# Graph attention with output projections in row halves: the bias addition on GpSimd moved two steps up

**Profiler page.** The page is one execution under the profiler, slowest core; times in us unless marked ns, Lnnn a source line. Parts: engine busy times, 40 slices in busy tenths (PEclk is TensorE's granted clock), DMA queues, the critical chain, the costliest instruction groups (busy, mean ns, idle before and its releaser), DMA issues. The chain is left out here.

```text
span 3876.3 us, 89817 instructions
## 1 busy us (share of the span) xinstructions
PE 3728.2 (96%) x34816; PEld 2616.2 (67%) x34816; DVE 2548.3 (66%) x5124; ACT 2245.2 (58%) x3735; POOL 1470.7 (38%) x1286
## 2 busy tenths in 40 slices
PE   7999999999999999999999999999999999999998
PEld 6888888888875666666666666666666666666665
DVE  5343433434338777777777777777777777777775
ACT  3232222322227677776777777677777767777774
POOL 0000000000014555555555555555555555555554
PEclk9999999999999999999999999999999999999999
DMA  6544545445465555555555555555555555555552
GB/s 233 195 184 168 194 167 195 184 171 194 168 189 139 147 157 145 153 148 150 151 148 156 145 153 149 150 152 147 155 145 153 148 150 152 147 155 145 153 149 90
DMA packets 295039, 618.09 MB, mean 159 GB/s; under 512 B 29200, under 2 KB 61968, under 8 KB 294672
## 3 DMA queue, kind: packets, MB, share of 16 engines
q1 hardware_dynamic: 294672, 613.01, 52.6%
HBM read 411.57 MB, written 201.33 MB: 158 GB/s over the span
## 5 line engine op out<-in xcount | busy, mean ns | idle before, releaser
L611 POOL TENSOR_SCALAR probs<-probs,recip 128x1024 f32<-128x1024 f32 x1024 | 1153.9, 1127 | 2382.1 <-DVE recip L706 2382.1
L700 DVE CUSTOM_DVE_ANT_0 probs<-s_ps,mask 128x1024 f32<-128x1024 f32 x1024 | 1245.6, 1216 | 59.3 <-PE s_ps L764 59.3
L645 ACT ACTIVATE probs<-probs,low 128x1024 f32<-128x1024 f32 x1024 | 1182.5, 1155 | 132.6 <-DVE low L700 132.6
L794 PE MATMUL y_ps<-pT,v_sb 128*64 128x512 f32 x4096 | 964.8, 602 | 98.5 <-ACT pT L651 96.6
L711 DVE COPY pT<-t_ps 128x512 f32<-128x512 f32 x1024 | 697.6, 681 | 431.2 <-PE t_ps L778 431.0
L778 PEld LDWEIGHTS t_ps<-ident,probs 64*128 64x128 f32 x16384 | 645.0, 138 | 403.8 <-issue 321.3
L651 ACT COPY pT<-t_ps 128x512 f32<-128x512 f32 x1024 | 601.2, 587 | 503.0 <-PE t_ps L778 492.8
L778 PE MATMUL t_ps<-ident,probs 64*128 64x64 f32 x16384 | 696.7, 224 | 10.8 <-DVE pT L711 10.7
L764 PE MATMUL s_ps<-k_hl,q_hh 64*128 64x512 f32 x4096 | 686.0, 411 | 5.4 <-PEq L94 4.2
L794 PEld LDWEIGHTS y_ps<-pT,v_sb 128*64 128x64 f32 x4096 | 278.6, 136 | 483.0 <-issue 465.5
L363 DVE SCALAR_TENSOR_TENSOR lo_out<-qk_ps,bqk,hi_out 128x1024 fp32r<-128x1024 f32 x128 | 164.3, 1284 | 434.7 <-ACT hi_out L274 434.7
(11 more groups left out here) (70 smaller groups left out, 4124.5 us busy)
## 6 DMA issues: line engine op xcount, KB each, us to landing
k_hl<-qk_scratch SPq DMA_DIRECT2D x512, 256.0 KB, 4.2
qk_scratch<-hi_out SPq DMA_DIRECT2D x128, 512.0 KB, 2.6
qk_scratch<-lo_out SPq DMA_DIRECT2D x128, 512.0 KB, 2.6
q_hh<-qk_scratch SPq DMA_DIRECT2D x256, 256.0 KB, 4.0
q_ll<-qk_scratch SPq DMA_DIRECT2D x256, 256.0 KB, 4.2
v_sb<-v_scratch SPq DMA_DIRECT2D x128, 512.0 KB, 5.0
v_scratch<-v_out SPq DMA_DIRECT2D x64, 512.0 KB, 2.9
xy<-in_x SPq DMA_DIRECT2D x128, 256.0 KB, 2.7
```

The lines of the kernel that those rows point to most:

```text
L611: nc.gpsimd.tensor_scalar(probs[:, j, :], probs[:, j, :], recip[:, j:j + 1], 1.0, ALU.mult, ALU.mult).then_inc(normed, 1)
L645: nc.scalar.activation(probs[:, j, :], probs[:, j, :], ACT.Exp, bias=low[:, j:j + 1], scale=-1.0, accum_out=total[:, j:j + 1]).then_inc(ex ...
L700: nc.vector.tensor_tensor_reduce(probs[:, j, :], s_ps[k % 2][:, :], mask[:, qt, :], 1.0, 3.0e38, ALU.add, ALU.min, low[:, j:j + 1]).then_i ...
L794: mm = pe.matmul(o_ps[rows, :], v_sb[:, slot, t, rows], pT[:, slot, hd, t, :], start=(t == 0), stop=(t == T - 1))
```

**Old kernel.**

- time, median of 3 (lowest, highest): 3878.92 us (3875.04, 3879.86)
- profiled execution: time, span: 3878.09 us, 3876.3 us
- TensorE busy (matmul): 3728.2 us, 96% of the span
- VectorE busy: 2548.3 us, 66%
- ScalarE busy: 2245.2 us, 58%
- GpSimd busy: 1470.7 us, 38%
- granted TensorE clock, mean: 0.998

**Task.**

```python
h = jnp.maximum(_layernorm(x, axis=-1), 0.0)
q = (h @ Wq + bq).reshape(b, n, H, HD)        # k, v in the same way
scores = jnp.einsum('bqhd,bkhd->bhqk', q, k) / jnp.sqrt(jnp.float32(HD))
scores = scores + (1.0 - adj)[None, None, :, :] * -1000000000.0
attn = jax.nn.softmax(scores, axis=-1)
out = jnp.einsum('bhqk,bkhd->bqhd', attn, v).reshape(b, n, d)
x = x + (out @ Wo + bo)
```

**Modification.** The bias addition of each output projection inside the batches stands two steps earlier in GpSimd's program: ahead of the scaling of row k0 - 2, where it stood behind the scaling of row k0 - 1 (k0 is the projection's step). Nothing else moves; what each engine computes and waits for stays the same, and the additions of the last six projections (in flush) keep their place.

```diff
@@ attend_stage, the program of gpsimd, batch @@
                         add_y(b - back, t)
                     if not first or k >= 1:
                         norm(b, k - 1)
-                    for back, t in outs(k, first):
+                    for back, t in outs(k, first, -2):
                         add_bo(b - back, t)
```

**Effect.** New time over old: 0.973, so faster.

The kernel after the change takes 3772.82 us (median; 3771.38 to 3774.84) beside 3877.49 us for the kernel before (3875.04 to 3879.86): a ratio of 0.973, 95% interval 0.9714 to 0.9747, or 104.7 us less (four executions of each).

What follows compares the result with a forecast made beforehand. The prediction took TensorE, busy 96% of the span, to bound the attention stage. Removing 0.80 us in about 121 projections gives 97 us; less a few us for new waits, 92 us gained, from 3878 to 3787 us, range 3775 to 3815.

Steps and rivals of the forecast that it cites:

- Which wait sets the end: Attention: TensorE's 91.7 us wait in 115 times ahead of line 794's weighing; VectorE waits 124.0 us for GpSimd's bias addition.
- The releaser: TensorE's weighing after a projection: it waits for VectorE's count y_half_added, not ScalarE's pT copy, which the row names.
- Room on GpSimd: GpSimd, ahead of the scaling started at 2505.11: 1.83 us idle, so the 1.30 us addition fits and delays no scaling.
- When VectorE's addition would end: VectorE, one projection: addition from 2508.34 to 2509.03, TensorE released at 2509.28, some 0.2 us before the transposes end.
- The size of the stall: TensorE ahead of the weighing: the wait of 0.80 us falls away in about 121 projections, 97 us.
- The deduction for new waits: TensorE: a few us left for replacement waits, copies or score tiles now ending last; 92 us gained.
- The other side: VectorE's copies and mask pass set the period, TensorE waits elsewhere, time stays 3878 us; within 0.2% given 0.05.

**Why the prediction had the mechanism right and the size too small.**

**The main cause.** In the kernel before, TensorE lost about 0.86 us after each of 122 output projections inside the batches, because the next weighing of values waited for VectorE's addition of one half of y, and that addition waited for GpSimd's addition of the bias. The change puts GpSimd's addition early enough, TensorE's stall goes, and 104.7 us with it (3877.49 to 3772.82 us). With the bias addition left in its old place and only the weighing's wait for VectorE's addition taken away, the kernel took 3772.22 us, the same gain. With the bias addition early but VectorE's addition made late by a mask pass, it took 3915.85 us (one run).

**Which wait sets the end: right.** The prediction put the gain on TensorE's idle time ahead of the weighing, not on VectorE's 124 us of waiting for GpSimd. The kernel before with the weighing's wait for VectorE's addition taken out shows the two apart: VectorE still waited 123.3 us, and TensorE's stall was gone. Idle time of VectorE was worth nothing except through the count that it made late.

**The releaser: right, against the profile's row.** The row of before named ScalarE's pT copy (the copy of one transposed half to SBUF) as what ended the stall, and the prediction held against it that the count of copies which the weighing needs had already been needed by the transposes before it. In one projection of the kernel before, the copy

```profile
2509.62 0.59 ACT L651 COPY pT<-t_ps 128x512 f32<-128x512 f32 x1 [0.21 <-PE t_ps L778]
```

ended at 2510.21, VectorE's addition at 2510.10, and the weighing started at 2510.35; the copy only happened to be last. After the change the weighing starts before that copy does (2502.10 and 2502.24). With VectorE's addition made later, the weighing's row names the addition, with 133.4 us. The Trainium skill's page "Perfetto Trace Analysis", section "Optimization Strategy", says to find what a gap waits on by identifying its semaphores and the instructions that will update them, and that checking the source for the dataflow may make sense; the runs here agree, since the row alone pointed at an engine that the kernel without the weighing's wait for VectorE (3772.22 us) clears.

**Room on GpSimd: right.** The 1.30 us of the addition was to fit into 1.83 us of idle time ahead of a scaling. After the change 0.57 us of idle time are left there, and no scaling is late. The place isn't delicate: one step up instead of two gives 3772.27 us.

**When VectorE's addition would end: right.** It was to follow its copy at once and to release TensorE some 0.2 us before the transposes were through. After the change it starts as the copy ends, ends at 2501.55, and TensorE starts the weighing at 2502.10 with no wait shown; with the 0.24 us from VectorE's end to TensorE's start that was measured with VectorE's addition made late, when TensorE did wait for it, the spare time is 0.3 us.

**The size of the stall: too small, the first of two steps that missed.** The prediction took 0.80 us for a projection from the idle time in the trace and multiplied it by 121, for 97 us. The stall measured 0.86 us: a unit of eight steps went from 21.19 to 20.33 us, and from the start of the transposes to the weighing it went from 1.45 to 0.58 us. Over 122 projections that is 105 us, 8 us more than the prediction's product. The idle time understates the stall because the transposes' recorded time overlaps with what follows them: it is 0.65 to 0.66 us, and without a stall the weighing starts 0.58 us after their start. So about 0.07 us of each stall stood in the trace as busy time. Over the whole execution TensorE's busy time fell by 6.9 us (3728.2 to 3721.3 us) although it does the same work, and its idle time by 96.3 us (148.1 to 51.8 us), together the 103.2 us between the two profiled spans (3876.3 and 3773.1 us). The Trainium skill's page "Perfetto Trace Analysis", section "Identifying the Most-Contended Engine", says that TensorE's matmul busy share is no good measure of how close it is to its roofline, because pipelined instructions look smaller in the trace. The trace agrees as far as it goes: the same matmuls count 3728.2 us where stalls break them up and 3721.3 us where they follow one another.

**The deduction for new waits: wrong, the second.** About 5 us were taken off for copies or score tiles that would now end last. They didn't: from 1250 to 3700 us TensorE is busy 2450.00 of 2450.00 us after the change (2357.14 us before), so nothing took the wait's place and the spare time of 0.3 us always sufficed. The two misses, 8 us and 5 us, point the same way and make the forecast gain of 92 us fall 13 us short. Another 1.4 us come from where the sum began: 3878.92 us, the median of three executions, which with a fourth is 3877.49 us. The range reached down to 3775 us, a gain of 104 us, and the measured time lies 2 us below it.

**The other side: no sign of it.** That the limit was really VectorE's copies and mask pass, with TensorE waiting as long elsewhere in the unit, would have shown as new idle time on TensorE. There is none from 1250 to 3700 us, and VectorE is busy 67% of the span after the change, TensorE 99%.

**What to carry to other kernels.**

A wait between two helper engines costs only through the count it delays, so follow that count to the engine that sets the end; here 124 us of VectorE waiting for GpSimd mattered because TensorE waited on VectorE's addition, and dropping that one wait, for a bank that the weighing doesn't write, gave the same 105 us as moving the addition. When a wait has several semaphores, read in the code which of them can be unmet at that point before believing the releaser that a row names. For the size of a stall that repeats, take the distance from start to start, or the period of the loop, against the same stretch without the stall, and not the idle time behind matmuls whose records overlap with what follows: 0.86 us beside 0.80 us here.

**What had not been expected.**

The spare time of VectorE's count is only about 0.3 us in a unit of 20.33 us, and yet TensorE has no idle time at all from 1250 to 3700 us. VectorE's addition also became a little shorter: 680 ns at the median beside 691 ns. An early bias addition alone doesn't give that, as with it and VectorE's addition put behind the mask pass the median was 686 ns. What does is open, and it isn't on TensorE's path.
